# Small-head cross-attentions: the last value chunk moves a step on, GpSimd splits the maxima, unused products run in three steps

### What does this kernel compute?

```python
q = _split_heads(Q @ Wq + bq)          # Q = layernorm(x): 2 x 256 x 128
k = _split_heads(K @ Wk + bk)          # K = V = the context: 2 x 512 x 128
v = _split_heads(V @ Wv + bv)
scores = jnp.einsum('bhqd,bhkd->bhqk', q, k) * scale
P = jax.nn.softmax(scores, axis=-1)
O = jnp.einsum('bhqk,bhkd->bhqd', P, v)
```

### What does the change do?

Four edits, all in the small-head attentions (a < 2); line numbers of the changed kernel are higher by 18 to 22.

- **The split goes from DVE to POOL.** A new function `split_max(a)` on POOL makes it in five chained instructions, with multiplications by -1 in place of copies, and waits for all eight reductions of the group. split_max(0) stands behind the fills of `onebv`, split_max(1) between `rstd_of(3)` and `rstd_of(4)`. DVE keeps the split for a = 2 only.
- **DVE waits, from step 2 on, for the split of the group two before**, since it overwrites the same half of `mxs`.
- **The last value chunk moves.** `probs_values(a, step - 3, [2, 3])` in part 3 becomes chunk [2] there and chunk [3] in part 0 of the next step, behind that part's products for the maxima and ahead of its exponent products.
- **Unused products also in step 2**: two in each part, into bank 7.

```diff
+            def split_max(a):
+                for g in range(G):
+                    m = mxs[:, g % 2, :, :]
+                    to = mp[:, g % 2, :, :, :]
+                    r = mr[:, :].rearrange("p (t h) -> p t h", t=2)
+                    pool.wait_ge(s.smax_read, MAXB[a] + 8 * (g + 1))
+                    if groups(a, g) >= 2:
+                        pool.wait_ge(s.m_turned, groups(a, g) - 1)
+                    link(pool.tensor_scalar(to[:, :, 0, :], m, -1.0, None, ALU.mult))
+                    link(pool.tensor_tensor(r, m, to[:, :, 0, :], ALU.add))
+                    link(pool.tensor_scalar(to[:, :, 1, :], r, -1.0, None, ALU.mult))
+                    link(pool.tensor_tensor(r, r, to[:, :, 1, :], ALU.add))
+                    pool.tensor_scalar(to[:, :, 2, :], r, -1.0, None, ALU.mult).then_inc(s.m_ready, 1)
+                    pool.wait_ge(s.m_ready, groups(a, g) + 1)
+
+            split_max(0)
             rstd_of(1)
             rstd_after(2)
             rstd_of(3)
+            split_max(1)
             rstd_of(4)
...
                 for step in range(G + 4):
+                    if a < 2 and 2 <= step < G:
+                        dve.wait_ge(s.m_ready, groups(a, step) - 1)
...
-                    if step < G:
+                    if step < G and a == 2:
...
-                        if a < 2 and step < 2:
-                            for _ in range(3):
-                                pe.matmul(bank(6), identb[:, :], Kparts[:, 0, 0:SK] if a == 0 else onesel[:, :, :],
+                        if a < 2 and step < 3:
+                            for _ in range(3 if step < 2 else 2):
+                                pe.matmul(bank(6 if step < 2 else 7), identb[:, :], Kparts[:, 0, 0:SK] if a == 0 else onesel[:, :, :],
                                           start=True, stop=True)
+                        if part == 0 and a < 2 and 0 <= step - 4 < G:
+                            probs_values(a, step - 4, [3])
...
-                            probs_values(a, step - 3, ([], [0], [1], [2, 3])[part])
+                            probs_values(a, step - 3, ([], [0], [1], [2] if a < 2 else [2, 3])[part])
```

### What did one profiled run look like?

How to read it: one execution, slowest core, us unless ns; L and a number is a source line. 1 busy time by engine, 2 the same in 40 slices (tenths; PEclk the granted TensorE clock), 3 DMA queues, 4 the chain that set the end, 5 groups by cost and what they waited for, 6 DMA issues and landing times.

```text
span 590.4 us, 8868 instructions
## 1 busy us (share of the span) xinstructions
PE 521.4 (88%) x3233; PEld 287.5 (49%) x3236; DVE 357.4 (61%) x947; ACT 302.1 (51%) x495; POOL 41.8 (7%) x71
## 2 busy tenths in 40 slices
PE   5889986999978899879889589999999867887997
PEld 2234433667832344344546234555557555544665
DVE  6877815266567778159534737787874387532654
ACT  6456772533210667625636449887874044553411
POOL 4100002000000000000054000000000220000000
PEclk9988999999998799999999879999999989998999
DMA  4679100024024100000000000000000500000000
GB/s 139 194 222 383 56 2 31 1 86 130 0 71 121 81 1 3 1 0 1 0 0 1 1 1 0 1 2 0 1 1 2 214 1 1 2 1 1 1 0 18
DMA packets 11466, 26.15 MB, mean 44 GB/s; under 512 B 2112, under 2 KB 6592, under 8 KB 10784
## 3 DMA queue, kind: packets, MB, share of 16 engines
q1 hardware_dynamic: 11424, 25.59, 13.2%
HBM read 22.44 MB, written 3.15 MB: 43 GB/s over the span
## 4 chain that ended last, share of the span: by engine, by line
PE 69%; DVE 15%; ACT 8%; issue 5%; POOL 1%; DMA 1%; SPq 0%; DVEq 0%; ACTq 0%; POOLq 0%
DVE mxs L837 6%; PE ps L1539 5%; PE ps L1550 5%; PE ps L1565 5%; PE ps L1671 5%; PE ps L1923 5%; PE ps L1662 5%; PE ps L1484 4%; PE ps L1386 4%; PE ps L1418 3%; PE ps L1932 2%; PE ps L1615 2%; ACT Kst L612 2%; PE ps L1799 2%; PE ps L1602 1%
## 5 line engine op out<-in xcount | busy, mean ns | idle before, releaser
L837 DVE TENSOR_REDUCE mxs<-ps 128x1 f32<-128x512 f32 x128 | 81.4, 682 | 20.4 <-PE ps L1386 20.2
L547 ACT ACTIVATE PR<-ps 128x1024 f32<-128x1024 f32 x80 | 76.5, 972 | 33.4 <-PE ps L1418 17.1
L919 DVE TENSOR_REDUCE nm<-ps 128x1 f32<-128x512 f32 x64 | 41.1, 685 | 25.3 <-PE ps L1539 25.3
L1386 PE MATMUL ps<-Kst,Qst 84*128 84x512 bf16 x128 | 46.6, 415 | 10.5 <-DVE mxs L837 6.6
L1625 PE MATMUL ps<-ctxT,const_t 128*128 128x512 f32 x86 | 42.3, 639 | 6.0 <-DMA const_t<-in_const 6.0
L588 ACT COPY PR<-ps 128x512 f32<-128x512 f32 x64 | 37.9, 595 | 16.9 <-PE ps L1550 16.9
L556 ACT COPY Qst<-ps 12x1024 bf16<-12x1024 bf16 x24 | 24.0, 1000 | 43.5 <-PE ps L1457 35.0
L596 ACT ACTIVATE Qst<-ps,nm 128x512 f32<-128x512 f32 x64 | 45.4, 709 | 1.5 <-DVE nm L919 1.3
L1418 PE MATMUL ps<-Qst,Kst 84*128 84x256 bf16 x256 | 41.9, 290 | 0.3
L1484 PE MATMUL ps<-PR,VX 128*9 128x256 f32 x512 | 40.4, 411 | 0.0
L1550 PEld LDWEIGHTS ps<-const_t,Qst 128*128 128x128 f32 x256 | 27.5, 140 | 24.2 <-DVE Qst L902 11.8
(11 more groups left out here) (347 smaller groups left out, 831.6 us busy)
## 6 DMA issues: line engine op xcount, KB each, us to landing
Kst<-k_rows SPq DMA_DIRECT2D x48, 96.0 KB
FC<-in_fc SPq DMA_DIRECT2D x2, 2048.0 KB, 12.2
Qst<-q_rows SPq DMA_DIRECT2D x48, 48.0 KB
FC<-in_w SPq DMA_DIRECT2D x1, 2048.0 KB, 7.6
k_rows<-REP SPq DMA_DIRECT2D x12, 128.0 KB, 2.9
REP<-in_w SPq DMA_DIRECT2D x1, 1536.0 KB, 6.6
q_rows<-REP SPq DMA_DIRECT2D x20, 64.0 KB, 2.0
FC<-in_w2e SPq DMA_DIRECT2D x1, 1024.0 KB, 9.7
```

What stands on the lines that cost most here:

```text
L547: act.activation(PRg[:, g % 2, u * 1024:u * 1024 + width], bank(3 + 2 * (n % 2), 2)[:, 0:width], ACT.Exp, scale=scale).then_inc(s.p_ready, 1)
L837: i = dve.tensor_reduce(m[:, u // 4, u % 4:u % 4 + 1], bank(n % 2), AX_X, ALU.max)
L1386: i = pe.matmul(bank(n % 2), Qst[0:ROWS_A, b, h, q0:q0 + P], Kst[0:ROWS_A, b, h, :], start=True, stop=True)
```

### What were the times without the change?

| | |
|---|---|
| runs, median (lowest to highest) | 592.8 us (591.93 to 595.13), 3 runs |
| the profiled execution | 592.17 us |
| its span, first to last instruction | 590.4 us |
| mean granted clock of TensorE | 0.965 |
| busy: PE, DVE, ACT, POOL | 521.4, 357.4, 302.1, 41.8 us |
| DVE's reductions to maxima, line 837 | 128, 81.4 us |

### What did the forecast say?

PE and DVE hold each other up in the two small-head attentions, except step 3, slowed by PE's clock. Second attention -7.0, first -2.0, sum -9.0 us: 583.8 us from 592.8, own range 581.5 to 586, 8 in 10 581 to 590.

### Faster or slower?

New time over old: 0.9899, so faster.

The changed kernel takes **588.0 us** (median; 587.63 to 588.61, 4 runs), beside 593.96 us (591.93 to 596.31) for the kernel before on the same chip: a ratio of **0.9899** (95% interval 0.9857 to 0.9942), some 6 us less. Forecast were 583.8 us and a range of 581 to 590: the time lies inside, 4.2 us above the forecast. In what follows the intervals of ratios leave out executions in a slower, disturbed state. The profiled execution has a span of 585.8 us against 590.4, and a mean granted clock of 0.968 against 0.965.

The account below looks back on a forecast made before the run.

Parts of the forecast that it names:

- The deciding term: Step 3 of each small-head attention: clock stays at 2.4 GHz, so 6.2 us against 11.46, -5.25 us.
- the rival with one fall: Clock still falls in step 3 of one of the two attentions: +5.25, total 589.0 us; chance 0.24.
- The stall: First attention, first turn of maxima: PE waits for group 0's split, queued on POOL behind context copy and fills; +3.1 us.
- Step 1: Second attention, step 1: DVE is what is late, so the split leaving it shows in full, -0.70 us.
- Step 4: Second attention, step 4: loses its low-clock remainder but gains the moved chunk, 6.95 to 6.6, -0.35 us.
- POOL hidden: POOL's split takes about 1.7 us (bounds 1.4 and 5.2), hidden with some 2.6 us margin before PE needs it.
- the rival in which its chain is the new bound: PE's turn of maxima, steps 2 to 8: a POOL chain of 5.2 us makes PE wait; total 600.0 us; chance 0.05.
- why the clock stays up: Unused products of step 2 fill PE's waits before the fall, so the clock stays at 2.4 GHz through step 3.
- term (4): Steps 5 to 7: moved chunk and split together remove PE's 0.38 us wait; net -0.17 a step, -0.5 an attention.
- the move does nothing in steady steps: Rival, steady steps: PE waits for ScalarE's copy instead; 6 steps x 0.17 = +1.0 us, inside the forecast's range; no separate chance.
- Step 2: Second attention, step 2: PE takes over as bound, with unused products added; 5.8 against 5.95, -0.15 us.
- The restart price: First attention after the stall: PE's long wait lowers the clock, +1.15 us (0 to 2.5).

### Why the prediction came out as it did

**Right.** *The deciding term*: step 3 was forecast at 6.2 us with the clock at 1.00 and took 6.28, -5.18 for -5.25. The median of 588.0 lies nearer to the 589.0 of the rival with one fall than to 583.8, but it isn't that rival: the clock was up in step 3 of both attentions, and the missing gain lies elsewhere. *The stall*: +3.1 forecast at the first turn, +3.5 measured, of which 0.2 is a later first product. PE idled 2.29 us there instead of 3.8, since in this execution the clock had fallen in step 0 (6.70 us instead of 5.34) and brought PE to the turn late; the two overlap. *Step 1*: -0.70 forecast, -0.58 measured (5.98 to 5.40). *Step 4*: -0.35 forecast, -0.24 measured. *POOL hidden*: its split takes 1.44 us, the lower end of the bounds, and the rival in which its chain is the new bound has nothing for it. The Trainium skill, page "GPSIMD Engine Reference", introduction, has the engine at about half of VectorE's speed on elementwise work: the trace agrees roughly, 1.44 us against 0.70, which by the instruction (five against four) is 0.29 against 0.18.

**Wrong: why the clock stays up.** The prediction put it to the unused products. They can be enough (added alone, the clock held) and are not needed (taken away from the changed kernel, it held too); the split off DVE does it alone. The size was right by luck: the change had two causes in it, and the one that the prediction left out carries the term without the one that it named. What the two have in common is less idle time of PE before step 3. By the earlier trace rows and the windows above PE idled 1.26 us of step 2 before, 0.66 with the split on POOL, 0.50 with the unused products, 0.20 with both; with the chunk moved alone the clock fell. The longest single idle time in steps 1 to 3 before the fall was 0.59 us. The Trainium skill, page "TensorE: Matmul & The Clock Gate", section "A second HAM failure mode: psum-queue depth-cycling", tells of a kernel that cycles through PSUM banks and idles so often for a moment that the clock swings: the trace of before agrees, with waits of at most 0.59 us and a fall of 10.2 us all the same. No run tells apart whether the sum, the count or the length of the waits decides.

**Wrong: the steady steps, term (4).** The forecast was -0.5 us an attention, -0.17 a step, and steps 5 and 6 gained nothing. Three starts of PE in step 6 of the kernel before that the earlier trace rows left out, then the beginning of the same step after:

```profile
221.94 0.60 PE L1418 MATMUL ps<-Qst,Kst 84*128 84x256 bf16 x4
222.38 0.40 PE L1499 MATMUL ps<-const_t,scr 128*128 128x128 f32 x2
...
226.69 0.60 PE L1418 MATMUL ps<-Qst,Kst 84*128 84x256 bf16 x4
```

```profile
215.20 0.64 PE L1406 MATMUL ps<-Kst,Qst 84*128 84x512 bf16 x2
215.77 0.62 PE L1504 MATMUL ps<-PR,VX 128*9 128x256 f32 x8
216.32 0.61 PE L1438 MATMUL ps<-Qst,Kst 84*128 84x256 bf16 x4
216.88 0.44 PE L1519 MATMUL ps<-const_t,scr 128*128 128x128 f32 x2
217.16 0.60 PE L1406 MATMUL ps<-Kst,Qst 84*128 84x512 bf16 x2
```

Compared piece by piece, from start to start, the gain is there: u2 and u3 come without the gap, 0.43 instead of 0.82 with it (217.16 to the exponent products at 217.59). The costs that the forecast named are there too: two chunks apart are 0.55 each (215.77 to 216.32) instead of 0.99 together, +0.11, and u5 waits for its reduction, +0.10. Two more were missing. First, what stands ahead of a value chunk takes some 0.1 longer than elsewhere: a set of exponent products is 0.53 ahead of chunks (226.69 to 227.22) and 0.44 ahead of the turn of the output (221.94 to 222.38), and the pair u0, u1, 0.44 before, is 0.57 ahead of the moved chunk (215.20 to 215.77), +0.13. A chunk put apart pays that once more. Second, the turn of the output comes 0.56 behind the exponent products instead of 0.44, +0.12, and u2 0.28 behind the turn instead of 0.35, -0.07. Sum: -0.39 + 0.11 + 0.10 + 0.13 + 0.12 - 0.07 = 0.00. The step that failed is the price of the moved chunk, 0.11, which comes to 0.29 with the terms it left out.

The 0.12 is the wait for ScalarE that the prediction counted at nothing. Its copy of the result, in the changed kernel:

```profile
216.46 0.37 ACT L582 COPY scr<-ps 128x256 f32<-128x256 f32 x1 [0.29 <-PE ps L1504]
```

It starts when the moved chunk is done, ends at 216.83, and PE turns at 216.88. With the reductions halved the same place reads:

```profile
198.11 0.61 PE L1407 MATMUL ps<-Kst,Qst 84*128 84x512 bf16 x2
198.65 0.62 PE L1505 MATMUL ps<-PR,VX 128*9 128x256 f32 x8
199.20 0.61 PE L1439 MATMUL ps<-Qst,Kst 84*128 84x256 bf16 x4
199.76 0.44 PE L1520 MATMUL ps<-const_t,scr 128*128 128x128 f32 x2
```

The 0.56 stays (199.20 to 199.76), also 0.54 of the 0.57 for the pair (198.11 to 198.65), so neither is a wait for DVE; what went are 0.10 at u5 and 0.03 at u1, the 0.13 by which that step was shorter. The rival "the move does nothing in steady steps", at +1.0 by PE's wait for ScalarE's copy, is what happened, with that wait as one of two causes.

**Wrong: the account of the moved chunk.** Its 0.44 was taken off step 3, which gives a chunk to step 4. Steps 4 to 7 take one and give one. The last arrives at the head of step 8, ahead of its exponent products, where the stretch ends: 7.14 instead of 6.71. A moved piece leaves one place and arrives in another. The prediction let it leave step 3 and arrive in step 4, which passes one on in turn, and booked nothing for the last arrival: +0.4 us in each attention. Step 2 is a small miss too: -0.15 forecast, +0.14 measured (5.95 to 6.09), since of the unused products 0.84 us showed.

**The restart price** was taken as 1.15 us, with a bound of 2.5. The traces show 0 (PE idle 2.29 us, the profiled execution of the changed kernel), +1.8 (idle 4.00, the chunk back) and +3.8 (idle 4.15, the changed kernel once more). So it differs between executions of one kernel. In the four traces with this stall the clock fell either in step 0, where the stall hides the loss (2.29, and 2.32 in the version without the unused products of step 2), or within the stall (4.00 and 4.15), never in both places.

**Sum.** Second attention: -7.0 forecast, -5.43 measured (56.96 to 51.53 us from its start to step 8); of the 1.6 missing, steps 5 and 6 are 0.3, step 7 0.6, step 2 0.3, the others the rest. First attention: -2.0 forecast, -1.3 measured (-1.5 from its own first product, which came 0.2 later). The work between the two gave back 0.9 us: the clock was at 0.50 for 3.4 us between 88 and 93, which it wasn't in the trace before. Behind the second attention another 1.2 us came in, and from the causal attention on 2.5 were given back. So 4.6 us are left of 9.0 by the spans, 6 by the medians. The prediction named such moves of the clock's falls in its range and didn't price them.

### What carries over to other kernels?

When TensorE's clock falls in a stage that looks full, look at the stage before it: there many short waits for a slower partner were enough, and taking a piece off the partner's queue was worth 5.7 us an attention, some 4.4 of it as clock, while the 0.7 us of the piece itself, twice, was the small part. Unused products that bridge waits are a remedy to test one by one, since where the wait is gone they only cost, and where TensorE has little to do (steps 0 and 1 here) removing them lost the whole gain. Before moving work to an idle engine, read what stands in its queue ahead of it, here a copy that waits for a DMA: one place further up in that queue took a stall of 3.5 us away, and the time fell by some 4 us (with overlapping intervals).

### What did the runs show of the hardware?

- A fall of the clock is dear and its length varies: in most of these traces it lasts 3.4, 6.8, 10.2 or 13.7 us, and once each 27.3, 37.5 and 51.2. Through a stretch bound by PE it cost some 4.4 us for 10.2 at the low level (step 3 before, against the run with the unused products alone), 3.8 for 10.2 (behind an idle time of 4.15 us) and, with a wait of 2.46 us in it, 7.9 for 13.7.
- In the PE-bound part of a fall PE was busy throughout (10.00 of 10 us; 32.00 of the 32 us from 37 to 69 in the run with no unused products at all), and still the clock stayed down for 10.2 and 51.2 us. Being busy didn't bring it back at once.
- The same kernel on one chip had mean clocks from 0.964 to 0.977 and times from 590.37 to 585.52 us, in step with one another. With causes this fine, the clock of each execution belongs beside its time.
- Five chained operations of 8 columns on POOL take 1.44 us, 0.20 to 0.23 each and 0.29 to 0.32 from start to start.
